# The algebra behind the far message loop: sums turned in three parts, column algebra on pairs

### Which function is being tuned?

```python
def _mobius_add(x, y, c):
    x2, y2, xy = sum(x*x), sum(y*y), sum(x*y)          # over the last axis, kept
    num = (1.0 + 2.0*c*xy + c*y2) * x + (1.0 - c*x2) * y
    den = 1.0 + 2.0*c*xy + c*c*x2*y2
    return num / clip(den, MIN_NORM)

def _L1_gnn_ref(x, adj, att_w, att_b):
    x_tan = _logmap0(x, c)
    x_loc = _logmap(x[:, None, :], x[None, :, :], c)
    att = sigmoid((x_tan @ att_w[:d])[:, None] + (x_tan @ att_w[d:])[None, :] + att_b) * adj
    support_t = einsum('ij,ijd->id', att, x_loc)
    return _proj(_expmap(x, support_t, c), c)

x = _layernorm(x + _L0_gnn_ref(x, adj, ...))
x = _layernorm(x + _L1_gnn_ref(x, adj, att_w, att_b))
```

### What was edited?

Three things are altered. First, the sums: the eight tiles of the first half are turned back before the messages of the last unit, into `WRK`; the second half is copied, turned, scaled and multiplied by bank of four tiles; the weight sums (a product of `FT` with ones) go to a free part of `ACC`, eight tiles behind the last messages and eight at the very end. Second, the chain of column operations is rewritten: columns that undergo the same operation lie side by side in `S`, and one instruction on `pair(...)` (32 values in each partition) does both; some operations (`al`, `ci`) move ahead of the loop, and `tangent_ready` is raised by another operation. Third, ahead of the loop the squared norms `x2`, `pn`, `m1` are formed before the last bank of attention products and not behind it. The constant `CENTRE` moves to another place in the arena.

```diff
...
-COLS = ["rs", "lnr", "d", "sq", "rs2", "d2", "mean", "var", "lnv", "rstd", "x2", "pn", "ipn", "la", "lb",
-        "phi", "lc", "rc", "m1", "p1", "s1", "al", "ww", "xw", "m", "im", "th", "ca", "cb", "cd",
-        "k", "n2", "sc", "xt", "scol", "srow", "ideg", "ci",
+COLS = ["rs", "lnr", "d", "sq", "rs2", "d2", "mean", "var", "lnv", "rstd", "x2", "xt", "n2", "pn", "ipn", "la", "lb",
+        "lc", "rc", "m1", "p1", "s1", "al", "xw", "ww", "phi", "m", "im", "th", "ca", "cb", "cd",
+        "k", "sc", "scol", "srow", "ideg", "ci",
         "rp", "cp", "last_r", "first_c", "last_c", "lo", "hi", "thr", "mask", "e1", "e2",
...
         fM = [at(40, U), at(44, U), at(56, U)]
-        IDB, CENTRE = at(52, P, BF16), at(53, P)
+        IDB, CENTRE = at(52, P, BF16), at(60, P)
...
+        def pair(n):
+            return S[:, COLS.index(n):COLS.index(n) + 2, :]
+        def both(n):
+            return c_(n).unsqueeze(1).to_broadcast([P, 2, T])
         def bc(n):
...
                         ins = nc.tensor.matmul(ACC[:, c], XMD[:, j, :], fM[u % 3][:, c], start=j == 0, stop=j == T - 1)
-                    ins.then_inc(s_fmm, 1)
+                        if u == H * T - 1:
+                            ins.then_inc(raises(f"far_bank{UB + n}_summed"), 1)
+                    if u < H * T - 1:
+                        ins.then_inc(s_fmm, 1)
+                def far_sums_turned(tiles_):
+                    for t in tiles_:
+                        ins = nc.tensor.matmul(WRK[:, t * P:(t + 1) * P], FT[:, t * P:(t + 1) * P], CENTRE, start=True, stop=True)
+                    return ins
+                def far_weights(tiles_):
+                    for t in tiles_:
+                        ins = nc.tensor.matmul(ACC[:, U + t:U + t + 1], FT[:, t * P:(t + 1) * P], ones[:, 0:1], start=True, stop=True)
+                    return ins
...
                         adjacency_unit(u + 1)
+                far_sums_turned(range(T // H)).then_inc(raises("far_sums_back0"), 1)
                 far_messages(H * T - 1)
-                pe.wait_ge(*reached("far_sums1"))
-                by_tile(ACC, tile_of(FT), CENTRE).then_inc(raises("far_sums_back"), 1)
-                for t in range(T):
-                    ins = nc.tensor.matmul(WRK[:, t:t + 1], FT[:, t * P:(t + 1) * P], ones[:, 0:1], start=True, stop=True)
-                ins.then_inc(raises("far_weight_sums"), 1)
+                far_weights(range(T // H))
+                for h in range(UB):
+                    pe.wait_ge(*reached(f"far_sums{h + 1}"))
+                    far_sums_turned(bank_tiles(UB + h)).then_inc(raises(f"far_sums_back{h + 1}"), 1)
+                far_weights(range(T // H, T)).then_inc(raises("far_weight_sums"), 1)
...
-            def tangent_squares():
-                for t in range(T):
+            def tangent_squares(tiles_=range(T)):
+                for t in tiles_:
                     ins = f(TB[:, t, :], TN[:, t, :], ACT.Square, accum_out=c_("n2")[:, t:t + 1])
...
                         copy(FT[:, 0:U], ACC[:, 0:U]).then_inc(raises("far_sums0"), 1)
-                act.wait_ge(s_fmm, H * T)
-                copy(FT[:, U:N], ACC[:, 0:U]).then_inc(raises("far_sums1"), 1)
-                act.wait_ge(*reached("far_tangent"))
-                tangent_squares().then_inc(raises("far_tangent_squared"), 1)
+                for h in range(UB):
+                    act.wait_ge(*reached(f"far_bank{UB + h}_summed"))
+                    copy(FT[:, bank(UB + h)], ACC[:, bank(h)]).then_inc(raises(f"far_sums{h + 1}"), 1)
+                act.wait_ge(*reached("far_tangent0"))
+                tangent_squares(range(T // H))
+                for h in range(UB):
+                    act.wait_ge(*reached(f"far_tangent{h + 1}"))
+                    ins = tangent_squares(bank_tiles(UB + h))
+                ins.then_inc(raises("far_tangent_squared"), 1)
             act.wait_ge(*reached("wgT"))
...
-            def tangent_products():
-                for t in range(T):
+            def tangent_products(tiles_=range(T)):
+                for t in tiles_:
                     ins = dot("xt", t, XC[:, t, :], TN[:, t, :], TA[:, t, :])
...
                 next_features(n)
-            attention_products(NB - 1)
-            dve.wait_ge(s_w1, 32)
-            dve.wait_ge(s_w3, 48)
             link(tt(c_("x2"), c_("var"), c_("rstd"), ALU.mult))
...
             ts(c_("m1"), c_("x2"), -1.0, None, ALU.add, ALU.bypass).then_inc(raises("norm2"), 1)
+            dve.wait_ge(*reached("norm2"))
+            attention_products(NB - 1)
+            dve.wait_ge(s_w1, 32)
+            dve.wait_ge(s_w3, 48)
             link(ts(c_("p1"), c_("x2"), 1.0, None, ALU.add, ALU.bypass))
+            link(ts(c_("al"), c_("x2"), -1.0, 1.0, ALU.mult, ALU.add))
+            link(ts(c_("ci"), c_("al"), MIN_NORM, None, ALU.max, ALU.bypass))
+            link(nc.vector.reciprocal(c_("ci"), c_("ci")))
+            link(ts(c_("ci"), c_("ci"), MIN_NORM, None, ALU.mult, ALU.bypass))
             dve.wait_ge(*reached("norm"))
...
                 far_link(ts(c_("alpha"), c_("alpha"), -2.0 * CUBIC_A, None, ALU.mult, ALU.bypass))
-                dve.wait_ge(*reached("far_sums_back"))
-                tt(TN, tiles(ACC), bc("alpha"), ALU.mult).then_inc(raises("far_tangent"), 1)
-                dve.wait_ge(*reached("far_tangent"))
-                far_link(tangent_products())
+                for h, own in enumerate((range(T // H), bank_tiles(UB), bank_tiles(UB + 1))):
+                    rows = slice(own[0], own[-1] + 1)
+                    scale = c_("alpha")[:, rows].unsqueeze(2).to_broadcast([P, len(own), D])
+                    dve.wait_ge(*reached(f"far_sums_back{h}"))
+                    tt(TN[:, rows, :], tiles(WRK)[:, rows, :], scale, ALU.mult).then_inc(raises(f"far_tangent{h}"), 1)
+                    dve.wait_ge(*reached(f"far_tangent{h}"))
+                    ins = tangent_products(own)
+                far_link(ins)
                 dve.wait_ge(*reached("far_weight_sums"))
-                far_link(tt(c_("s1"), WRK[:, 0:T], c_("alpha"), ALU.mult))
+                far_link(tt(c_("s1"), ACC[:, U:U + T], c_("alpha"), ALU.mult))
                 dve.wait_ge(*reached("far_tangent_squared"))
-            ts(c_("al"), c_("m1"), -1.0, None, ALU.mult, ALU.bypass).then_inc(raises("tangent_ready"), 1)
-            link(stt(c_("s1"), c_("xt"), -2.0, c_("s1"), ALU.mult, ALU.add))
-            link(tt(c_("xw"), c_("al"), c_("xt"), ALU.mult))
-            link(tt(c_("cd"), c_("s1"), c_("x2"), ALU.mult))
-            link(tt(c_("xw"), c_("xw"), c_("cd"), ALU.subtract))
-            link(tt(c_("ww"), c_("al"), c_("n2"), ALU.mult))
-            link(tt(c_("cd"), c_("s1"), c_("xt"), ALU.mult))
-            link(tt(c_("ww"), c_("ww"), c_("cd"), ALU.subtract))
-            link(tt(c_("ww"), c_("ww"), c_("al"), ALU.mult))
-            link(tt(c_("cd"), c_("s1"), c_("xw"), ALU.mult))
-            link(tt(c_("ww"), c_("ww"), c_("cd"), ALU.subtract))
+            stt(c_("s1"), c_("xt"), -2.0, c_("s1"), ALU.mult, ALU.add).then_inc(raises("tangent_ready"), 1)
+            dve.wait_ge(*reached("tangent_ready"))
+            link(tt(pair("d"), pair("xt"), both("al"), ALU.mult))
+            link(tt(pair("rs2"), pair("x2"), both("s1"), ALU.mult))
+            link(tt(pair("xw"), pair("d"), pair("rs2"), ALU.subtract))
+            link(tt(pair("d"), pair("xw"), pair("s1"), ALU.mult))
+            link(tt(c_("ww"), c_("sq"), c_("d"), ALU.subtract))
             ts(c_("ww"), c_("ww"), 0.0, None, ALU.max, ALU.bypass).then_inc(raises("w_norm2"), 1)
-            link(ts(c_("ci"), c_("al"), MIN_NORM, None, ALU.max, ALU.bypass))
-            link(nc.vector.reciprocal(c_("ci"), c_("ci")))
-            link(ts(c_("ci"), c_("ci"), MIN_NORM, None, ALU.mult, ALU.bypass))
             dve.wait_ge(*reached("w_norm"))
...
             ts(c_("m"), c_("m"), 40.0, None, ALU.min, ALU.bypass).then_inc(raises("w_norm_clipped"), 1)
+            link(ts(c_("im"), c_("im"), -2.0, None, ALU.mult, ALU.bypass))
             dve.wait_ge(*reached("w_exp"))
...
             link(nc.vector.reciprocal(c_("th"), c_("th")))
-            link(ts(c_("th"), c_("th"), -2.0, 1.0, ALU.mult, ALU.add))
-            link(tt(c_("k"), c_("th"), c_("im"), ALU.mult))
-            link(tt(c_("xw"), c_("xw"), c_("k"), ALU.mult))
+            link(stt(c_("k"), c_("th"), -0.5, c_("im"), ALU.add, ALU.mult))
+            link(tt(pair("xw"), pair("xw"), both("k"), ALU.mult))
+            link(tt(c_("ww"), c_("ww"), c_("k"), ALU.mult))
             link(ts(c_("xw"), c_("xw"), 2.0, 1.0, ALU.mult, ALU.add))
-            link(tt(c_("ww"), c_("ww"), c_("k"), ALU.mult))
-            link(tt(c_("ww"), c_("ww"), c_("k"), ALU.mult))
-            link(tt(c_("ca"), c_("xw"), c_("ww"), ALU.add))
-            link(tt(c_("cd"), c_("x2"), c_("ww"), ALU.mult))
-            link(tt(c_("cd"), c_("cd"), c_("xw"), ALU.add))
-            link(ts(c_("cd"), c_("cd"), MIN_NORM, None, ALU.max, ALU.bypass))
```

(43 more changed lines are left out.)

### What does the profiler show before the change?

One profiled execution on the slowest core, in us unless ns is written; L12 is line 12 of the kernel. 1 busy time (PEld: TensorE's weight loads), 2 busy tenths in 40 slices (PEclk: granted clock), 3 DMA queues, 4 the chain that ended last, 5 costly groups with the idle time before them and its releaser, 6 DMA issues.

```text
span 856.2 us, 10404 instructions
## 1 busy us (share of the span) xinstructions
PE 699.1 (82%) x3690; PEld 365.9 (43%) x3690; DVE 588.8 (69%) x989; ACT 407.5 (48%) x664; POOL 209.0 (24%) x198
## 2 busy tenths in 40 slices
PE   4788989995993469999994283795989999899895
PEld 3555544442452224444444263342334444344463
DVE  3664059999497668888885867897788778811414
ACT  3776130001214177767763466735677677501314
POOL 3664007776000000000002012764234323200000
PEclk9999999996997589999998565797899999999999
DMA  8862961211000000000000013980000000496001
GB/s 307 297 246 97 421 274 47 56 53 43 1 1 8 3 1 0 1 0 1 1 0 1 1 50 105 419 349 12 0 1 1 1 1 0 168 422 246 1 1 49
DMA packets 20695, 78.90 MB, mean 92 GB/s; under 512 B 2976, under 2 KB 10144, under 8 KB 12448
## 3 DMA queue, kind: packets, MB, share of 16 engines
q1 hardware_dynamic: 15776, 56.17, 17.2%
q0 software_dynamic: 4864, 22.03, 7.0%
HBM read 58.26 MB, written 19.92 MB: 91 GB/s over the span
## 4 chain that ended last, share of the span: by engine, by line
PE 44%; DVE 24%; issue 17%; ACT 7%; POOL 6%; DMA 1%; POOLq 0%; DVEq 0%; SPq 0%; ACTq 0%
PE PS L515 12%; DVE arena L1363 8%; PE PS L803 6%; POOL arena L507 6%; ACT arena L1022 5%; PE PS L577 5%; PE PS L777 4%; PE PS L638 4%; PE PS L598 3%; PE PS L792 3%; DVE arena L1433 2%; DVE arena L1432 2%; DVE arena L1366 2%; DVE arena L1378 1%; PE PS L781 1%
## 5 line engine op out<-in xcount | busy, mean ns | idle before, releaser
L1022 ACT ACTIVATE arena<-PS 128x1024 f32<-128x1024 f32 (+6 forms) x85 | 75.6, 894 | 189.0 <-PE PS L515 52.4
L1022 ACT ACTIVATE arena<-arena 128x128 f32<-128x128 f32 (+16 forms) x129 | 108.7, 844 | 104.2 <-DVE arena L1366 85.8
L515 PE MATMUL PS<-AT,arena 128*128 128x512 bf16 x576 | 130.3, 384 | 11.7 <-DVE arena L1363 11.7
L1022 ACT ACTIVATE arena<-arena,S 128x128 f32<-128x128 f32 (+1 forms) x116 | 84.2, 726 | 30.9 <-DVE S L1366 22.1
L963 PE MATMUL PS<-AT,arena 128*128 x372 | 89.2, 391 | 0.0
L515 PEld LDWEIGHTS PS<-AT,arena 128*128 128x128 bf16 x576 | 55.8, 99 | 76.9 <-issue 13.8
L437 POOL DMA_INDIRECT arena<-in_x_dram,arena x64 | 61.3, 958 | 64.0 <-DVE arena L1433 44.8
L1369 DVE SCALAR_TENSOR_TENSOR arena<-arena 128x1024 f32<-128x1024 f32 (+3 forms) x51 | 61.0, 1196 | 16.6 <-ACT arena L1022 16.1
L1363 DVE TENSOR_TENSOR arena<-PS,arena 128x1024 f32<-128x1024 f32 (+7 forms) x55 | 60.2, 1104 | 11.8 <-PE PS L792 7.3
L1363 DVE TENSOR_TENSOR AT<-PS,AT 128x512 bf16<-128x512 f32 x64 | 40.5, 685 | 34.0 <-ACT AT L1022 33.8
L598 PE MATMUL PS<-ident,arena 128*128 128x128 f32 x256 | 42.4, 313 | 24.6 <-DVE AT L1363 14.3
(11 more groups left out here) (233 smaller groups left out, 1097.1 us busy)
## 6 DMA issues: line engine op xcount, KB each, us to landing
arena<-in_adj_dram SPq DMA_DIRECT2D x16, 1024.0 KB, 6.7
adjacency_transposed<-AT SPq DMA_DIRECT2D x16, 1024.0 KB, 14.8
AT<-adjacency_transposed SPq DMA_DIRECT2D x16, 1024.0 KB, 20.9
arena<-in_x_dram,arena POOLq DMA_INDIRECT x64, 2.5
features<-XC SPq DMA_DIRECT2D x1, 1024.0 KB, 5.1
weighted_features<-arena SPq DMA_DIRECT2D x1, 1024.0 KB, 5.2
out_dram<-XC SPq DMA_DIRECT2D x4, 256.0 KB, 2.3
AT<-adjacency_transposed,arena POOLq DMA_INDIRECT x16, 13.7
```

The source lines that it names most:

```text
L515: return nc.tensor.matmul(ACC[:, bank(n)], lhs[:, k, :], src[:, k, bank(n)], start=first, stop=k == T - 1 and lhs is XSl and not closing, ...
L1022: return nc.scalar.activation(out_, in_, func, **kw)
```

### How long did it take before?

| | before |
|---|---|
| median of 3 runs | 857.56 us (857.54 to 860.94) |
| the profiled execution | 857.99 us, its span 856.2 us |
| TensorE matmul busy | 699.1 us (82%) |
| VectorE busy | 588.8 us (69%) |
| ScalarE busy | 407.5 us (48%) |
| GpSimd busy | 209.0 us (24%) |
| chain that ended last | PE 44%, DVE 24%, issue 17%, ACT 7%, POOL 6% |
| granted TensorE clock, mean | 0.904 of full |
| granted clock, 440 to 460 us | 1.00 |
| granted clock, 460 to 480 us | 0.57 |

### What happened to the run time?

The edit hardly moved the run time (-0.41%).

| | before | after |
|---|---|---|
| median of 13 runs | 858.28 us (857.44 to 860.94) | 855.47 us (853.73 to 856.32) |
| ratio of the runs, 95% interval | | 0.9959 (0.9950 to 0.9969) |
| profiled execution, its span | 857.99 us, 856.2 us | 853.73 us, 851.6 us |

The kernel became 0.41% faster, 2.8 us by the medians. The profiled execution of after is the fastest of its 13, so the traces, which are of one execution each, show a larger gain: its span is 4.6 us shorter. What follows goes through that span stretch by stretch.

A forecast was written before the change was run, and what follows sets the result against it. The prediction took a serial mid-kernel stretch, where TensorE, ScalarE and VectorE take turns, as the bound. Savings of 5.1 us (sums), 3.1 (algebra) and 0.3 (norms) make 8.5 us, giving 849.1 us, range 846.5 to 851.5.

The forecast's parts named there:

- The sums: Between the last messages and the column algebra: early and overlapped turns start the algebra near 460.2 us, saving 5.1 us.
- The algebra: Column operations behind the far loop: fewer small operations at 0.21 us each, saving some 3.1 us.
- the stand: Behind the exponential: a VectorE scalar operation waits until GpSimd's 2048-column fill ends; it stood 1.74 us before.
- figure without the stand: Column algebra: the saving would be 4.4 us if VectorE's scalar operation did not wait for GpSimd's fill.
- The norms: Ahead of the loop: norms before the products let ScalarE's logarithms overlap them; moved operations refill most, leaving 0.3 us.
- each us saved should reach the end: Serial mid-kernel stretch: TensorE, ScalarE and VectorE take turns and nothing else runs, so the 8.5 us shorten the whole kernel.
- strongest way to the other side: TensorE's dense stretch behind 540 us: low clock for another 20 us costs some 10 us, giving 859; slower chance 0.02.

### Why was the prediction wrong?

**Main cause.** By the traces the change saves 8.9 us where it acts, close to the 8.5 us that the prediction summed, and TensorE's granted clock takes 3.7 us of it back. The clock had fallen to half within 2 us behind TensorE's last weight sums (at 463.0 us before, 459.1 us after). With it still down, the fp32 products that spread the row logits over all partitions (the broadcasts), with the small products between them, ran at 0.51 of full clock after the change and at 0.80 before it. The same work took 11.5 us instead of 7.7. With 72 extra products that kept the clock up through this stretch, the changed kernel took 847.8 us and the kernel before, with the same ones, 858.2 us: 10.3 us apart, where 2.8 us were left without them. By the traces 9.4 us lie between these two directly behind the broadcasts; part of the rest is a late spell of low clock, 1.6 us, that only one of them met.

**The sums: right in size.** The prediction moved half of the turns under the last unit and overlapped the rest by bank, for 5.1 us. Measured from the last operation of the loop to the algebra it is 5.3 us (15.8 to 10.5). Its own steps did not add up, though: bank 3 turned at 457.4 us, 0.6 us of scaling and 1.2 us of squares give 459.2 us, and it used 460.2. In the trace the missing us is there: VectorE began to scale the last bank 0.7 us behind its turns, as it was still at the products of the bank before, and later stood 0.45 us for ScalarE's last squares.

**The algebra: right, the stand included.** It counted 0.21 us for each operation less and expected that a scalar operation of VectorE would still stand until GpSimd's fill of 2048 columns ended, so that only what lies behind the fill would save time, 3.1 us. Measured from the algebra's first operation to the first new feature: 3.2 us. From that start to the end of the stand it was 5.7 us and is 5.6, behind it 7.5 and 4.3. (Its figure without the stand, 4.4 us, should have been 4.2, 20 operations of 0.21.) The fill ran from 463.29 to 465.09 us and VectorE's scalar operation of 16 values from 464.03 to 465.13, 1.10 us where its like take 0.17.

The Trainium skill (GPSIMD Engine Reference, section 1, Specifications) says that GpSimd shares its SBUF interfaces with VectorE, with contention for VectorE instructions in a two-port mode or with two SBUF inputs. The trace agrees in part. The scalar operation, which has one column as input, stood until the fill ended; in which mode it ran no row tells. For two inputs there was no contention with this fill, which reads no tile: within it a SCALAR_TENSOR_TENSOR took 0.17 us and two TENSOR_TENSOR of 32 values 0.40 us together, as elsewhere in this algebra.

**The norms: right.** 0.3 us forecast for forming them ahead of the last attention products. From the last features to the choice of the path the four kernels without this change take 8.6 to 8.7 us and the four with it 8.4.

**The step that failed: "each us saved should reach the end".** The prediction took the chain of waits as fixed behind the changed stretch. But the chain next runs through TensorE, whose speed depends on the granted clock, and the rise of that clock did not come earlier by as much as the work did. It came (by the trace's clock records) at 497.1 us before and 496.7 us after, 0.4 us earlier, while the broadcasts moved from 494.1 to 485.2 us, 8.9 us earlier. The prediction did name the clock as its strongest way to the other side, yet put it behind 540 us, where TensorE's work is dense, and gave it little chance. Behind 540 us nothing was lost: the low level ended 3.8 us earlier than before (544.9 to 541.1 us), and the lead stayed at 5.2 us. The row that mattered was in the trace of before: the first pair of the broadcasts took 2.07 us and the next pair 1.10 us, so the clock changed in the midst of them, on the chain, 16 us behind the stretch that was to shrink.

The Trainium skill (TensorE: Matmul & The Clock Gate, "Why this matters for your kernels") warns against idle gaps between bursts of matmuls, as they bring the clock down to the half. The traces agree that the products behind the gap met a clock of 0.50: TensorE was idle for 17.16 us ahead of the transposes before and for 13.96 us after. The clock was down ahead of these gaps already, from 463.0 and 459.1 us on, in shorter idle times of 4.4 and 1.7 us behind the weight sums.

**How much goes back differs between the parts of the change.** With the algebra and the norms alone the kernel took 855.5 us (ratio 0.9961), as much faster as with the whole change. Its broadcasts began at 491.6 us, 2.5 us earlier than before, the rise came 2.4 us earlier too (494.7 us), and the lead of 2.5 us was kept. With the sums alone it took 857.3 us (0.9984). There the broadcasts began 4.6 us earlier (489.5 us), the rise came 4.3 us later (501.4 us), all broadcasts ran at half speed, and the lead of 4.6 us fell to 0.9. So neither a fixed time nor the amount saved tells when the clock rises.

**What stays open.** What sets the moment of the rise was not found, and there is one trace of each kernel, so how far it wanders from execution to execution is not known. The median of the changed kernel lies 1.7 us above its profiled execution (855.47 against 853.73), and its runs show mean clocks from 0.898 to 0.906, the highest in the fastest run. That more time goes back by the clock in the other executions is likely from this, but not shown. A low spell at 790 to 794 us cost the changed kernel 1.6 us; that of the kernel before, at 743 to 746 us, left the lead as it was. What puts such spells where they are was not tried. Nor do the ends of the far loop agree: between two traces with the same instructions up to there (the kernel before, and the same with 36 extra products behind the loop) they differ by 2.8 us, so gains are read here over single stretches.

### What carries over to other kernels?

Where a saving ahead of TensorE work is summed up, look at the granted clock in that work first: if the clock rises in the midst of products that are on the chain, work that arrives earlier may run at half speed for longer, and part of the saving goes back. A change that shortens the idle stretch may only pay in full together with something that keeps TensorE busy in it; here 72 products that nothing reads were worth 7.6 us to the changed kernel (855.5 to 847.8 us) and about nothing to the kernel before. By the traces it is 6.1 us: 4.5 us up to the end of the broadcasts, and 1.6 us from a late spell of low clock that cost the execution without these products and not the one with them. Do not rank the parts of a change by what they save on the spot: the sums saved 5.3 us there and brought 0.16% alone, the algebra and the norms saved 3.5 us and brought 0.39%.

### What did the runs show of the hardware?

- TensorE's matmul records covered 11.46 of 12 us, fp32 products throughout, and the granted clock over those 12 us (485 to 497 us, changed kernel) was 0.51. With 48 extra bf16 products of 128x512 from 461.7 us on it was at full from 466.6 us (0.53 over 461 to 467 us in all, 1.00 over 467 to 475). The type alone does not decide it: in the kernel before the clock rose in the midst of the same fp32 products.
- The rise came 13 us after TensorE's first transposes behind the idle stretch in two kernels (before: 484.2 to 497.1 us; with the algebra and the norms alone: 481.6 to 494.7) and 22 us after them in two others (after: 475.2 to 496.7; with the sums alone: 479.5 to 501.4), with the same instructions from the transposes on. So the delay is not a fixed one here; its cause was not sought.
- While GpSimd filled 2048 columns with a constant (1.80 us), a VectorE scalar operation on 16 values took 1.10 us in the changed kernel and 1.74 us before, and ended within 0.05 us of the fill; its like take 0.17 us elsewhere.
